# Moving the last row's column sums from VectorE to GpSimd, and four score products the other way

### Which function is being tuned?

```python
def _L0_conv_ref(x, w_qkv, w_proj, b_proj, ln1_g, ln1_b, ln2_g, ln2_b):
    B, C, H, W = x.shape                      # 8, 128, 64, 64; K = 3, HEADS = 8
    patches = jnp.stack([x[:, :, i:i + Ho, j:j + Wo] for i in range(K) for j in range(K)], axis=2)
    xs = patches.reshape(B, C, P, NW).transpose(0, 3, 2, 1).reshape(B * NW, P, C)
    xs = _layernorm(xs, ln1_g, ln1_b)
    qkv = (xs @ w_qkv.T).reshape(B * NW, P, 3, HEADS, hd).transpose(2, 0, 3, 1, 4)
    q, k, v = (qkv[0], qkv[1], qkv[2])
    attn = jax.nn.softmax(jnp.einsum('bhpd,bhqd->bhpq', q, k) * hd ** (-0.5), axis=-1)
    o = jnp.einsum('bhpq,bhqd->bhpd', attn, v)
    o = o.transpose(0, 2, 1, 3).reshape(B * NW, P, C) @ w_proj.T + b_proj
    o = _layernorm(o, ln2_g, ln2_b)
    ...                                       # each window's 9 outputs are added back at their pixels
# then: x + that; a routed mixture of 8 experts; a convolution over the images' channels;
# a linear layer with batch statistics; and a sequential scan of 4096 steps
```

### What does the change do?

GpSimd makes the five adds of the fifth row too, after the wait for the second window sum and ahead of its products. It makes 8 of the 25 products, numbers 10, 13, 15, 17, 18, 20, 22 and 24, instead of the 12 odd ones; VectorE makes the other 17. The power for lnB comes after 3 of GpSimd's products instead of 7. Whoever reads the fifth row's sums waits for GpSimd's counter.

```diff
-BY_POOL = list(range(1, OFFS, 2))
-BY_DVE = list(range(0, OFFS, 2))
+BY_POOL = [10, 13, 15, 17, 18, 20, 22, 24]
+BY_DVE = [kk for kk in range(OFFS) if kk not in BY_POOL]
 DVE_RING, POOL_RING = 4, 7
-POOL_ROWS = 4
-DVE_ROWS = NB - POOL_ROWS
+POOL_ROWS = NB
+LNB_BEHIND = 3
...
-                e, a, o = ev_row[dy], hs_a[:, dy % 2], hs[:, dy]
+                e, a, o = ev_row[dy], hs_a[:, dy % 2] if dy < NB - 1 else hs_b, hs[:, dy]
...
-                    for dy in range(1, POOL_ROWS):
+                    for dy in range(1, NB - 1):
                         column_sums(i, dy)
+                if main:
+                    pl.wait_ge(S["vsum_step"], 5 * i + 3)
+                    column_sums(i, NB - 1)
                 if front:
-                    if main:
-                        pl.wait_ge(S["vsum_step"], 5 * i + 3)
-                    products(m, range(7))
+                    products(m, range(LNB_BEHIND))
                 if back:
                     pl.wait_ge(S["gs_ready"], j + 1)
                     power("lnB", rs[:], var[:], j)
                 if front:
-                    products(m, range(7, len(BY_POOL)))
+                    products(m, range(LNB_BEHIND, len(BY_POOL)))
...
                             if n == 2:
-                                ac.wait_ge(S["hsum_step"], (i + 1) * 5 * POOL_ROWS)
+                                ac.wait_ge(S["hsum_step"], i * 5 * POOL_ROWS + 20)
                             if n == 6:
-                                ac.wait_ge(S["hsum_dve"], 5 * DVE_ROWS * (i + 1))
+                                ac.wait_ge(S["hsum_step"], (i + 1) * 5 * POOL_ROWS)
...
                 if n == 2:
-                    ve.wait_ge(S["hsum_step"], (i + 1) * 5 * POOL_ROWS)
+                    ve.wait_ge(S["hsum_step"], i * 5 * POOL_ROWS + 20)
...
                 if n == 3:
-                    ve.wait_ge(S["hsum_dve"], 5 * DVE_ROWS * (i + 1))
+                    ve.wait_ge(S["hsum_step"], (i + 1) * 5 * POOL_ROWS)
...
-                        if main and n == 0:
-                            dve_column_sums(i, 0)
-                        if main and n == 2:
-                            dve_column_sums(i, 1)
-                            dve_column_sums(i, 2)
-                        if main and n == 3:
-                            dve_column_sums(i, 3)
-                            dve_column_sums(i, 4)
```

More of the change, by code:

```diff
@@ L194, in program @@
             prod_dve prod_pool reduced s2_ready s_turned smax_ready es_ready e_ready e_hi e_rest e_mid e_lo
-            dsum_step r_ready r_hi r_rest r_mid r_lo e_turned eT_ready e_spread ev_ready hsum_step hsum_dve vsum_step
+            dsum_step r_ready r_hi r_rest r_mid r_lo e_turned eT_ready e_spread ev_ready hsum_step vsum_step
             r_spread win_ready proj_mm sqy_ready vary_mm var_row var_turned vary_ready rsy_ready rsv_ready rc_ready cnt_ready
@@ L502, in column_sums @@
                 pl.wait_ge(S["ev_ready"], i * OFFS + NB * (dy + 1))
-                e, a, o = ev_row[dy], hs_a[:, dy % 2], hs[:, dy]
+                e, a, o = ev_row[dy], hs_a[:, dy % 2] if dy < NB - 1 else hs_b, hs[:, dy]
                 c = i * 5 * POOL_ROWS + 5 * dy
-                if dy >= 2:
+                if 2 <= dy < NB - 1:
                     pl.wait_ge(S["hsum_step"], c - 5)
@@ L990, in round_act @@
                             if n == 2:
+                                ac.wait_ge(S["hsum_step"], i * 5 * POOL_ROWS + 20)
+                            if n == 6:
                                 ac.wait_ge(S["hsum_step"], (i + 1) * 5 * POOL_ROWS)
-                            if n == 6:
-                                ac.wait_ge(S["hsum_dve"], 5 * DVE_ROWS * (i + 1))
                             ac.activation(sqy_slot[n], psY, ACT.Square, bias=bproj_c[:]).then_inc(S["sqy_ready"], 1)
@@ L1196, in window_std @@
                 ve.tensor_tensor(o_w, o_w, psR[:, n % 3, :], ALU.mult).then_inc(S["u_ready"], 1)
[L1198 to L1216, removed]
             def row_sums(i, n):
```

### Where does the old version spend its time?

One profiled execution on the slowest core, in us unless ns is written; L12 is line 12 of the kernel. 1 busy time (PEld: TensorE's weight loads), 2 busy tenths in 40 slices (PEclk: granted clock), 3 DMA queues, 4 the chain that ended last, 5 costly groups with the idle time before them and its releaser, 6 DMA issues.

```text
span 7992.6 us, 170010 instructions
## 1 busy us (share of the span) xinstructions
PE 7175.3 (90%) x61196; PEld 3601.6 (45%) x61901; DVE 4747.1 (59%) x8044; ACT 2344.5 (29%) x6594; POOL 3579.4 (45%) x2669
## 2 busy tenths in 40 slices
PE   6899999998999899899899989899899999999998
PEld 3444444444444444444444444444444444444444
DVE  5888888888888888888888888888400000000000
ACT  1222222322222232222223222222233333333333
POOL 4665666566566656666665666566200000000000
PEclk8999999999999999999999999999899999999999
DMA  0000000000000000000000000000000000000000
GB/s 14 13 12 18 12 12 12 18 12 12 17 13 12 12 18 12 12 17 13 12 12 18 12 12 17 13 12 12 19 21 24 24 21 21 24 24 21 24 24 18
DMA packets 149313, 128.85 MB, mean 16 GB/s; under 512 B 16024, under 2 KB 116512, under 8 KB 149280
## 3 DMA queue, kind: packets, MB, share of 16 engines
q1 hardware_dynamic: 149280, 128.43, 5.2%
HBM read 78.07 MB, written 50.33 MB: 16 GB/s over the span
## 4 chain that ended last, share of the span: by engine, by line
issue 37%; PE 29%; DVE 17%; POOL 13%; DMA 2%; DVEq 0%; POOLq 0%; ACT 0%; SPq 0%; ACTq 0%
POOL prod_p L497 7%; PE ps L559 6%; POOL rsy L545 5%; PE ps L780 4%; PE ps L731 4%; PE ps L852 3%; DVE prod_d L1110 2%; DMA out<-hs 2%; PE ps L617 1%; DVE win L1226 1%; POOL hs L364 1%; PE ps L565 1%; DVE win L1354 1%; PE ps L600 1%; PE ps L606 1%
## 5 line engine op out<-in xcount | busy, mean ns | idle before, releaser
L497 POOL TENSOR_TENSOR prod_p<-q,k_pad 128x512 f32<-128x512 f32 x768 | 1172.0, 1559 | 484.1 <-DVE win L1230 474.5
L294 DVE TENSOR_SCALAR ps<-hs,tiny 128x256 f32<-128x256 f32 x128 | 93.7, 733 | 2117.4 <-ACT hs L348 2113.9
L336 PE MATMUL ps<-spread,ident_b 128*128 128x512 bf16 x3415 | 1327.5, 390 | 0.2 <-issue 0.2
L328 PE MATMUL ps<-hs,v_rec 128*32 128x8 f32 x32768 | 1017.9, 186 | 211.6 <-ACT hs L348 208.9
L348 ACT ACTIVATE hs<-ps 128x8 f32<-128x8 f32 x4096 | 728.3, 178 | 1518.4 <-PE ps L328 1518.4
L328 PEld LDWEIGHTS ps<-hs,v_rec 128*32 128x32 f32 x32768 | 644.8, 108 | 1115.3 <-ACT hs L348 1114.9
L364 POOL TENSOR_TENSOR hs<-hs 128x256 f32<-128x256 f32 x128 | 109.6, 856 | 2136.6 <-ACT hs L348 2136.6
L1345 DVE TENSOR_TENSOR ev<-ps,v_pad 128x512 f32<-128x512 f32 x1280 | 848.1, 685 | 83.0 <-PE ps L731 78.7
L731 PE MATMUL ps<-eT,spread 120*128 120x512 bf16 x2048 | 673.4, 413 | 125.5 <-DVE win L1345 105.8
L507 POOL TENSOR_TENSOR hs_a<-ev 128x512 f32<-128x512 f32 x192 | 244.0, 1271 | 863.3 <-DVE ev L1345 863.3
L545 POOL TENSOR_TENSOR rsy<-vary,minus_half 128x16 f32<-128x16 f32 (+1 forms) x192 | 433.3, 2269 | 426.8 <-DVE vary L1180 426.8
(11 more groups left out here) (218 smaller groups left out, 11501.3 us busy)
## 6 DMA issues: line engine op xcount, KB each, us to landing
xh<-x_halo SPq DMA_DIRECT2D x64, 384.0 KB, 3.3
xres<-x_halo SPq DMA_DIRECT2D x64, 256.0 KB, 3.4
xb_scratch<-xb SPq DMA_DIRECT2D x64, 256.0 KB, 3.6
wx_scratch<-wx SPq DMA_DIRECT2D x64, 256.0 KB, 2.0
hs<-wx_scratch SPq DMA_DIRECT2D x32, 512.0 KB, 3.9
hs<-xb_scratch SPq DMA_DIRECT2D x32, 512.0 KB, 4.3
out<-hs SPq DMA_DIRECT2D x32, 512.0 KB, 5.0
ok<-valid SPq DMA_DIRECT2D x64, 20.0 KB, 1.7
```

Of the source, the lines that this page charges most:

```text
L328: m = pe.matmul(psZ[32 * g:32 * g + 32, h, IMGS * j:IMGS * (j + 1)], v_rec[:, 32 * g:32 * g + 32], prev, start=False, stop=True, skip_grou ...
L336: pe.matmul(ps[:, 7, :], ident_b[:], spread[:, 0:4, :], start=True, stop=True, skip_group_check=True)
L497: pl.tensor_tensor(rows(prod_p[:, n % POOL_RING, :]), rows(q[:]), head_shift(k_pad, SEQ[BY_POOL[n]]), ALU.mult).then_inc(S["prod_pool"], 1)
```

### How long did it take before?

| | before |
|---|---|
| median time, us | 7989.44 |
| profiled execution's own time, us | 7994.31 |
| its span, us | 7992.6 |
| busy TensorE / VectorE / ScalarE / GpSimd, us | 7175.3 / 4747.1 / 2344.5 / 3579.4 |
| mean granted TensorE clock | 0.978 |
| one round, first row sum to first row sum, us | 3199.41 to 3286.55 |
| a column add on GpSimd (L507), mean us | 1.27 |
| column adds of the last row on VectorE in that round (L1206, L1208, L1211, L1213, L1216), us | 0.68, 1.71, 1.58, 1.01, 0.68 |
| GpSimd's products (L497), count and mean us | 768, 1.559 |
| VectorE's products (L1110), count and mean us | 832, 0.679 |

### What happened to the run time?

Run time stayed within half a per cent, up by 0.33%.

The kernel became slower: 8014.57 us, median of 7 runs (8008.99 to 8026.39), against 7989.44 us, median of 7 (7980.4 to 7996.7). The ratio is 1.0033, with a 95% interval from 1.0021 to 1.0044. The profiled execution has a span of 8012.8 us at a mean granted TensorE clock of 0.968, against 7992.6 us at 0.978.

The account below looks back on a forecast made before the run. VectorE was taken to set the window stage's pace: 2.8 us saved less two 0.5 us stalls leaves 1.8 us, 1.3 counted; over 63 rounds 82 us, from 7989 to 7907 us, 8 times in 10 between 7840 and 7980 us.

Parts of the forecast that it names:

- VectorE loses five adds and gains four products, 2.8 us a round: Window stage: VectorE sheds adds worth some 5.2 us, gains products worth 2.4 us, so 2.8 us less per round.
- Two new stalls at 0.5 us each, 1.0 us a round: Window stage: VectorE's ring of four makes it wait for TensorE's reduction, 0.5 us each, leaving 1.8 us gain.
- GpSimd's last product ends 0.7 to 1.4 us earlier, and the inverse square root behind it too: Window stage: GpSimd wins its idle 1.36 us ahead of the lnB power; the 2.90 us root ends earlier too.
- 1.3 us of gain a round: Part of VectorE's 1.8 us counted per round, since GpSimd's inverse root partly sets when the next stage starts.
- The clock, a term put at nothing: Whole loop: the forecast sum held no term for TensorE's clock; it counted 1.3 us in each of 63 rounds.
- 63 full rounds, and nothing else: Whole kernel: the per-round gain of 1.3 us over 63 full rounds, 82 us; the recurrent scan behind does not change.
- The slower side: all eight GpSimd products as slow as the last five, 8065 us: Window stage: products at 1.81 us each start the root 1.2 us later, about 8065 us; slower by over 0.2%: 0.11.

### Why was the prediction wrong?

**The main cause.** The change gave VectorE all four products of the first two groups while its ring still held four. VectorE then had to wait for TensorE's reduction before it could begin the next group, and TensorE had to wait for four products in a row before it could reduce. These waits, 145.4 us on VectorE and 86.9 us on TensorE where there had been about 1 and 3, tied the two engines to each other. With 7 buffers in place of 4 (and GpSimd's 7 cut to 4) and the same split of work, the kernel took 7905.75 us instead of 8014.57. GpSimd's products then waited longer for TensorE, 25.0 us instead of 9.4, so its smaller ring shows no gain of its own.

**How about half of that came through the clock.** In 18 of 63 rounds TensorE's granted clock fell to 1.2 GHz a second time, about 16 us after the round's first row sum (its first addition for the windows), behind a wait of 0.94 us; those rounds took 90.37 us, against 86.16 us for an undisturbed round, one without any fall. With the work left as changed and only repeated matmuls put into TensorE's two gaps, these falls vanished from the profile and the kernel took 7961.89 us instead of 8014.57. The Trainium skill's page "TensorE: Matmul & The Clock Gate", section "What's actually happening", says that a monitor sets the clock by how busy the engine has been; the vanished falls agree. Idle time alone does not decide it: the kernel before, with two matmuls taken out of each of two steps of the window stage, kept a clock of 0.980 or 0.981 in seven runs of ten and had 0.955 to 0.968 in the other three. The Trainium skill's same page, section "Terms", prices throttled time by the share of the clock lost. By that, the change of the mean clock from 0.978 of 7992.6 us to 0.968 of 8012.8 us would cost 81 us by estimate. The rounds give 70 us, but not by that rule: in the kernel before, a fall at 6 us cost nothing.

**VectorE loses five adds and gains four products, 2.8 us a round.** Right in kind, and nearly so in size: the undisturbed round won 0.97 us on top of 1.44 us of new waits, 2.4 us together.

**Two new stalls at 0.5 us each, 1.0 us a round.** This is the step that failed. The stalls were seen and named, but too few and too short: there were three, and they were sized as in a round without a fall of the clock. VectorE's waits on its ring were 0.54 + 0.54 + 0.36 = 1.44 us in an undisturbed round, 2.05 us in a round with a fall about 6 us in, and 3.58 us in the mean of the 18 rounds in which the clock fell twice. Over the whole run they were 145.4 us, 2.3 us for each of 64 chunks.

**GpSimd's last product ends 0.7 to 1.4 us earlier, and the inverse square root behind it too.** Right in the undisturbed round: the root started 1.17 us earlier. That 1.3 us of gain a round could be counted on was too much already there, where it was 0.97.

**The clock, a term put at nothing.** This failed too. The sum took every round to be like the one that was read, and gave no reason why the falls of the clock would cost after the change what they cost before. The round that was read had no fall. In 27 of the 63 rounds before, the clock fell about 6 us in, and of the 20 of them without a further fall from 70 us on, 19 took 87.1 us all the same (one, with a longer fall, 89.1): VectorE never waited for its ring there, and TensorE's own small waits in the window stage, 0.33 and 0.45 us in a round without a fall, were gone, filled by the slower matmuls. After the change such a fall alone cost 1.0 us (87.15 against 86.16), and in 18 of 33 rounds a second one followed.

**63 full rounds, and nothing else.** The first chunk's products are made ahead of the loop, with nothing beside them. There the first 10 products in a row went to VectorE's ring of four. The timeline of VectorE before and after:

```profile
68.42 2.48 DVE L1110 TENSOR_TENSOR prod_d<-ps,k_pad 128x512 f32<-128x512 f32 x4 [11.28 <-ACT ps L921]
71.73 1.29 DVE L1110 TENSOR_TENSOR prod_d<-ps,k_pad 128x512 f32<-128x512 f32 x2 [0.83 <-PE ps L646]
73.44 4.31 DVE L1110 TENSOR_TENSOR prod_d<-ps,k_pad 128x512 f32<-128x512 f32 x7 [0.42 <-PE ps L646]
```

```profile
68.37 2.48 DVE L1111 TENSOR_TENSOR prod_d<-ps,k_pad 128x512 f32<-128x512 f32 x4 [11.28 <-ACT ps L922]
72.92 2.49 DVE L1111 TENSOR_TENSOR prod_d<-ps,k_pad 128x512 f32<-128x512 f32 x4 [2.07 <-PE ps L647]
77.42 2.48 DVE L1111 TENSOR_TENSOR prod_d<-ps,k_pad 128x512 f32<-128x512 f32 x4 [2.01 <-PE ps L647]
81.31 1.89 DVE L1111 TENSOR_TENSOR prod_d<-ps,k_pad 128x512 f32<-128x512 f32 x3 [1.41 <-PE ps L647]
84.01 1.29 DVE L1111 TENSOR_TENSOR prod_d<-ps,k_pad 128x512 f32<-128x512 f32 x2 [0.81 <-PE ps L647]
```

The loop's first row sum came at 129.4 us instead of 118.8. With the old split for the first chunk alone it was at 121.0 us, though the whole time, 8012.04 us, did not resolve it.

**The slower side: all eight GpSimd products as slow as the last five, 8065 us.** The prediction gave slower a chance of 0.11. Slower was right, that way was not: in the undisturbed round GpSimd finished earlier, and its products took 1.525 us in the mean over the run against 1.559.

What stays open: the second fall came in the rounds whose first fall began 5.82 to 6.34 us after the first row sum and not in the 15 where it began at 5.56 to 5.82, and why is not shown; nor is how much the smaller GpSimd ring did to the clock.

### What carries over to other kernels?

When work moves to an engine that hands its results on through a ring, hold the longest run of consecutive items that it makes against the depth of the ring: here four items in a row on a ring of four, with the clock falls and the later start that came with it, cost more than the 2.4 us a round that the move freed, and three more buffers, taken from the engine that makes less, turned 0.33% slower into 0.9% faster. Before the change, when VectorE never waited for TensorE's reductions in this stage, a fall of TensorE's clock about 6 us into a round cost nothing; once it waited for them, such a fall cost 1.0 us. So read several rounds, sorted by the clock, before multiplying one. And look at what the same code does ahead of the loop, where nothing hides it.

### What did the runs show of the hardware?

A fall of TensorE's clock can be free, and where it lies decides: before the change 19 rounds with one about 6 us in took 87.1 us, as did those without any, while 14 rounds whose only fall came about 72 us in took 88.5 us. With TensorE given less to do in the window stage of the kernel before, the mean clock was 0.980 or 0.981 in seven runs of ten and 0.955 to 0.968 in three, which took 8020 to 8058 us.

GpSimd's products took longer beside some of VectorE's work. In the round without a fall the first three took 3.56 us, 1.19 us each, while VectorE's products and scalings read one operand from PSUM; the next five took 8.90 us, 1.78 us each, while VectorE also made two row sums of which both operands lie in SBUF. These sums were longer too, 1.86 and 2.69 us against 1.75 us for the first one of the round, with GpSimd idle beside it. In the round with two falls, where the second of these sums began only at 3231.78 us, near the end of the products, the five took 7.35 us. The Trainium skill's page "SBUF — State Buffer", section "SBUF: two separate sides", says that a VectorE operation with two SBUF inputs and a GpSimd operation hold a shared pair of ports in turn, each for its whole instruction; the longer products agree with it, and no run here separates it from other causes.
